# Half-width products for two of three hidden taps, shared statistics of two layernorms, and an FFN one row later, in a row LSTM with a token RNN

## The chip, the cores and the metric

One core of a Trainium2 chip runs the kernel. The metric is device time in microseconds (us), the median of three runs. Before the change it is 2052.6 us (2052.18 to 2053.15).

## The reference, cut to what matters

The input x has 16 images, 128 channels, 64 rows (H) and 64 columns (W), in float32. Two residual blocks follow each other.

```
# 1. row LSTM over H, on the layernorm of x over channels
z_is = conv(ln(x), W_is masked to taps 0 and 1 of 3 along W) + b_is      # 4 x 128 channels
for each row:                                                            # sequential, 64 rows
    z = z_row + conv(h, W_ss, 3 taps along W, zero padding) + b_ss
    i, f, o = sigmoid(z[0:3]);  g = tanh(z[3])
    c = f * c + i * g;   h = o * tanh(c)
x1 = x + h
# 2. token RNN over all 4096 tokens (row by row), on the layernorm of each token
Wx = batchnorm_over_all_tokens(ln(x1) @ W.T)
y_t = sigmoid(Wx_t + y_(t-1) @ V.T)
out = x1 + y
```

## The kernel before, in words

Every product with fp32 accuracy is made from three fp16 products: high weights with high data, high weights with low data, low weights with high data. A tensor that goes to TensorE is therefore scaled, cast to its high part (ACT), and its low part is the scaled tensor less the high part (POOL or DVE).

Stage one runs over the 64 rows. All five engines have their own program, a function `row` called for each row in a fixed order (`rows`, L194), and semaphores are all that ties them together. The instructions of one engine run in program order. A row has 16 images x 64 columns = 1024 elements per channel, split in two groups of 8 images, each of 512 elements laid out by column, so that one column is eight neighbouring elements. TensorE (PE) works in eight slots a row: group 0, gates g, i, f, o (k = 0 to 3), then group 1. Slot 4g + k makes one gate of one group in one PSUM bank, `gate_ps[k]`.

The two taps of the input convolution share work between the columns of a pair. `shared` (L345) makes a half-width product of the even columns with the sum of the two taps' weights, into `s_ps[k % 2]`, three products of 256 columns; ACT's `copy` (L527) writes it into both columns of each pair in the gate's bank; `gate` (L355) adds six products of 256 columns for the differences between columns (`xa`), and then nine of 512 columns for the three taps of h. `shared` for slot s is issued after slot s - 2. The result goes through ACT (tanh for g, L539, sigmoids for i, f and o, L544) and DVE (`gate_i`, `gate_f`, `gate_o`, L746 to L767): `ig`, `fc`, `c`, tanh of c on ACT (L555), h = o * tanh(c) in the bank of gate o (L758), its high part on ACT (L562) and its low part on DVE (L760), and x1 = x + h (L767).

Around this, in the iteration of row r:
- LN1 (layernorm of x): DVE takes the statistics of row r + 2 from a transposed load (`block_stats`, L729, and five small operations in `token_stats`, L737 to L743), POOL the power -1/2 on 8 elements (`root`, L609), SP stores the 8 KB and reads them back to all partitions as 1 MB (`spread_stats`, L263 and L267), POOL normalizes row r + 1 (L614, L616) and takes two half-row differences (L624, L625), ACT and POOL split them (L491, L497, L638, L643).
- LN2 (layernorm of x1): PE transposes row r - 1 ahead of slots 2 and 3 (`to_tokens`, L382), DVE, POOL and SP do the same as for LN1 with their own statistics, root and store. POOL normalizes row r - 1 at the end of its iteration.
- FFN: ACT and POOL split the normalized row r - 2 (`yn`, L485 and L635), PE multiplies it ahead of slots 4 and 6 in the bank `q_ps` (`ffn_half`, L393), ACT evacuates it (L525), DVE takes its batchnorm statistics (L772) and SP stores it (L250, L256).

Stage two, the token RNN, starts when stage one has ended and runs to the end.

These lines of `row` give ACT's order of one row:

```
copy(r,0,1); gate_h(r-1,1); gate_g(r,0); copy(r,0,2); cast yn; gate_i(r,0); copy(r,0,3)
cast xe; gate_f(r,0); copy(r,1,0); cast xa; gate_c(r,0); gate_o(r,0); copy(r,1,1)
gate_h(r,0); gate_g(r,1); copy(r,1,2); evacuate 0; gate_i(r,1); copy(r,1,3)
gate_f(r,1); copy(r+1,0,0); evacuate 1; gate_c(r,1); gate_o(r,1)
```

Of the kernel before, what the change touches and what calls it, by code (L numbers as in the profile page):

```python
# [34 lines left out]
G = 2  # L35
# [6 lines left out]
MATRICES = TAPS + 1  # L42
X_FIRST, X_LAST, X_SUM, H_FIRST = 0, 1, 2, 3
# [17 lines left out]
PREP_MOST, PREP_SCALES = 4, 8  # L61
# [29 lines left out]
def build(nc, x_d, xt_d, wis_d, wss_d, bis_d, bss_d, wf_d, v_d, gamma_d, beta_d, out_d, force_exact=False):  # L91
    x1_d = nc.dram_tensor("x1_scratch", (C, SLICES, H, SC), F32, kind="Internal").ap()
    wx_d = nc.dram_tensor("wx_scratch", (C, SLICES, H, SC), F32, kind="Internal").ap()
    st_d = {ln: nc.dram_tensor(f"stats{ln}_scratch", (H, 2 * ROW), F32, kind="Internal").ap() for ln in (1, 2)}
    ctx = ExitStack()
    with ctx:
# [8 lines left out]
        def carve(size, dt=F32, of="slices"):  # L105
# [11 lines left out]
        xa = [[carve(2 * G * HALF, F16).rearrange("c (a n) -> c a n", a=2) for _ in range(2)] for _ in range(2)]  # L117
        assert SLOT <= taken["slices"]
        padded = carve(G * (GB + N)).rearrange("c (g n) -> c g n", g=G)
        normed = {1: padded[:, :, GB:], 2: carve(ROW)}  # L120
        even = padded[:, :, GB:].rearrange("c g (j q b) -> c g j q b", q=2, b=GB)[:, :, :, 0, :]
        odd = padded[:, :, GB:].rearrange("c g (j q b) -> c g j q b", q=2, b=GB)[:, :, :, 1, :]
        odd_before = padded[:, :, 0:N].rearrange("c g (j q b) -> c g j q b", q=2, b=GB)[:, :, :, 0, :]
        diffs = carve(2 * G * HALF).rearrange("c (a n) -> c a n", a=2)
# [3 lines left out]
        hs = [carve(ROW + 2 * G * GB, F16).rearrange("c (g n) -> c g n", g=G) for _ in range(2)]  # L128
# [3 lines left out]
        token = {ln: carve(2 * BLOCKS).rearrange("c (s i) -> c s i", s=2) for ln in (1, 2)}  # L132
        spread, within, var = ({ln: carve(BLOCKS) for ln in (1, 2)} for _ in range(3))
        halves = carve(BLOCKS)
# [10 lines left out]
        cells = carve(5 * N, F32, "extra")  # L145
        cell = [cells[:, g * N:(g + 1) * N] for g in range(G)]
        gg = cells[:, 2 * N:3 * N]
        tc = [cells[:, (3 + g) * N:(4 + g) * N] for g in range(G)]
# [24 lines left out]
        stats_done, stats_step, var_done, rs_done, st_out, bc_in, centred, normed_done, nhi_done, nlo_done = (  # L173
            {ln: sem(f"{name}{ln}") for ln in (1, 2)} for name in (
                "stats", "stats_step", "var", "rs", "st_out", "bc_in", "centred", "normed", "nhi", "nlo"))
# [18 lines left out]
        def rows(engine, row):  # L194


            def one(t):
                row(Row(t // PERIOD, t % PERIOD), stats1=t + 2 < H, ln1=0 <= t + 1 < H, gates=0 <= t < H,
                    ln2=0 <= t - 1 < H, ffn=0 <= t - 2 < H, t=t)
            for t in range(-2, PERIOD):  # L200
                one(t)
            with engine.Fori(1, H // PERIOD - 1) as i:
                for p in range(PERIOD):
                    row(Row(i, p), stats1=True, ln1=True, gates=True, ln2=True, ffn=True, t=None)
            for t in range(H - PERIOD, H + 2):
                one(t)
# [27 lines left out]
        def _(sp):  # L234
# [24 lines left out]
            def spread_stats(r, ln, t):  # L259

                sp.wait_ge(rs_done[ln], r.count(1, 1))
                row = st_d[ln][bass.ds(r.count(1), 1), :]
                sp.dma_start(row.rearrange("r (s c i) -> c (r s) i", s=2, i=BLOCKS), token[ln]).then_inc(st_out[ln], 16)  # L263
                sp.wait_ge(st_out[ln], r.count(16, 16))
                if t is None or t >= 1:
                    sp.wait_ge(normed_done[ln], r.count(1))
                sp.dma_start(bc[ln].rearrange("c s n -> c (s n)"),  # L267
                             row.rearrange("r n -> (r n)").partition_broadcast(C)).then_inc(bc_in[ln], 16)
# [7 lines left out]
            load_x(Row(0, 0), 0)  # L276

            def row(r, stats1, ln1, gates, ln2, ffn, t):
                if t is None or t + 3 < H:
                    load_x(r + 3, None if t is None else t + 3)  # L280
                if ln2:
# [6 lines left out]
                if t == H + 1:  # L288
                    sp.wait_ge(wx_out[0], 16 * (H - 1))
                    load_slice(0, 0, H - 1, early_in)  # L290
                if ln2:
                    spread_stats(r + -1, 2, None if t is None else t - 1)
                if ffn:
                    store_wx(r + -2, 0)
                if stats1:
                    spread_stats(r + 2, 1, None if t is None else t + 2)
                if t is None or t + 3 < H:
                    load_xt(r + 3, None if t is None else t + 3)
                if ffn:
                    store_wx(r + -2, 1)  # L300
# [9 lines left out]
            for ws in range(FIRST_KEPT):  # L310
# [6 lines left out]
                load_slice(ws, 0 if ws else H - 1, H, slice_in)  # L317
# [16 lines left out]
        def _(pe):  # L334
# [3 lines left out]
            for k in range(4):  # L338
                nc.tensor.matmul(gate_ps[k][:, :], hs[0][:, 0, 0:C], hs[0][:, 0, 0:N], start=True, stop=True)
# [4 lines left out]

            def shared(r, g, k, t):  # L345

                if k == 0 and g == 0:
                    pe.wait_ge(nlo_done[1], r.count(1, 1))
                cols = slice(g * HALF, (g + 1) * HALF)
                parts = triple(X_SUM, GATE_ROWS[k], *(xe[r.p][j][:, cols] for j in range(2)))  # L350
                for n, (w, v) in enumerate(parts):
                    last = nc.tensor.matmul(s_ps[k % 2][:, 0:HALF], w, v, start=(n == 0), stop=(n == len(parts) - 1))  # L352
                last.then_inc(sum_done, 1)

            def gate(r, g, k, t):  # L355
                pe.wait_ge(copy_done, r.count(8, 4 * g + k + 1))
                row = GATE_ROWS[k]
                cols = slice(g * HALF, (g + 1) * HALF)
                by_pair = gate_ps[k][:, :].rearrange("c (j q b) -> c q j b", q=2, b=GB)
                steps = []  # L360
                for a, tap in enumerate((X_FIRST, X_LAST)):
# [534 lines left out]
```

## Time and profile before

| | before |
|---|---|
| median of the runs, us | 2052.6 |
| profiled execution: its time / its span, us | 2054.5 / 2052.8 |
| PE busy, us (share of the span) | 1805.3 (88%) |
| DVE busy | 1243.5 (61%) |
| ACT busy | 1160.7 (57%) |
| POOL busy | 1328.7 (65%) |
| chain of work that ended last: PE, DVE, issue, DMA, POOL, ACT | 60%, 17%, 6%, 5%, 4%, 4% |
| mean granted clock of TensorE | 0.967 |

The busy time of an engine is the time in which it executes an instruction; waiting for a semaphore is not busy. The chain of work that ended last is followed back from the last instruction to what released each step. Stage one fills about 1780 us of the span.

### The profile page before, as it was taken

Reading aid. Unit: us, or ns where it says so; the run is one execution under the profiler, and the core shown is the slowest. Engines: PE = TensorE matmul, PEld = TensorE weight load, DVE = VectorE, ACT = ScalarE, POOL = GpSimd, SP = SyncE. Lnnn points to the kernel's source line nnn. Section 1 sums busy time; section 2 is a strip of 40 time slices with the busy share of each in tenths; the row PEclk is TensorE's granted clock in tenths of the full one; section 3 lists DMA queues with packets and bytes.
Section 4 is the critical chain, followed back from the end, with each engine's and each line's share of the span. In section 5 each row is a group of like instructions: output and inputs, shape, how many; then the busy total and the mean of one; then the engine's idle time right before and its main releaser. Section 6 shows DMA issues by size and latency. Waiting matters only on the chain.

```text
span 2052.8 us, 34233 instructions
## 1 busy us (share of the span) xinstructions
PE 1805.3 (88%) x10796; PEld 1109.3 (54%) x10796; DVE 1243.5 (61%) x2976; ACT 1160.7 (57%) x1986; POOL 1328.7 (65%) x720
## 2 busy tenths in 40 slices
PE   1999999999999999999999999999999999767770
PEld 1555555555555555555555555555555555456660
DVE  4655666656566666665666665665666666467680
ACT  2565555555655555556555555565555555457670
POOL 4676777777777777777777777777777777310110
PEclk9999999999999999999999999999999999879895
DMA  3465555555655556566555565566555554478999
GB/s 141 144 193 172 175 176 178 187 171 192 192 182 170 173 174 192 168 190 192 184 169 174 173 192 171 188 192 191 169 170 172 189 180 149 125 281 196 216 208 198
DMA packets 317569, 372.05 MB, mean 181 GB/s; under 512 B 45920, under 2 KB 267488, under 8 KB 300512
## 3 DMA queue, kind: packets, MB, share of 16 engines
q1 hardware_dynamic: 299872, 336.64, 51.1%
q0 software_dynamic: 16512, 33.55, 9.0%
q10 hardware_dynamic: 1152, 1.45, 0.2%
q8 instruction: 17, 0.28, 0.1%
q14 instruction: 16, 0.13, 0.0%
HBM read 223.75 MB, written 135.27 MB: 175 GB/s over the span
## 4 chain that ended last, share of the span: by engine, by line
PE 60%; DVE 17%; issue 6%; DMA 5%; POOL 4%; ACT 4%; DVEq 0%; ACTq 0%; POOLq 0%; SPq 0%
PE gate_ps L371 45%; PE s_ps L352 6%; DVE slices L740 5%; PE gate_ps L418 4%; DVE slices L729 3%; PE p_ps L382 3%; ACT gate_ps L544 2%; PE q_ps L393 2%; DVE extra L754 2%; DVE extra L753 2%; DVE slices L737 2%; DMA out<-slices 2%; DMA slices<-stats_scratch 2%; ACT gate_ps L533 1%; POOL slices L616 1%
## 5 line engine op out<-in xcount | busy, mean ns | idle before, releaser
L371 PE MATMUL gate_ps<-slices 128*128 128x512 f16 (+1 forms) x7608 | 1402.0, 337 | 40.9 <-ACT gate_ps L533 40.7
L371 PEld LDWEIGHTS gate_ps<-slices 128*128 128x128 f16 x7608 | 740.6, 98 | 547.4 <-ACT gate_ps L533 59.5
L614 POOL TENSOR_TENSOR slices<-slices 128x1024 f32<-128x1024 f32 x128 | 302.0, 2360 | 201.5 <-DMA slices<-stats_scratch 194.3
L544 ACT ACTIVATE gate_ps<-gate_ps,extra 128x512 f32<-128x512 f32 x384 | 286.7, 747 | 214.9 <-PE gate_ps L371 211.2
L609 POOL TENSOR_TENSOR slices<-slices 128x8 f32<-128x8 f32 x128 | 209.5, 1636 | 259.2 <-DVE slices L743 253.9
L616 POOL TENSOR_TENSOR slices<-slices 128x1024 f32<-128x1024 f32 x128 | 301.7, 2357 | 10.0
L729 DVE BATCH_NORM_STATS2 slices<-p_ps 128x6 f32<-128x128 f32 x512 | 114.0, 285 | 319.3 <-PE p_ps L382 319.3
L533 ACT COPY gate_ps<-s_ps 128x512 f32<-128x512 f32 x512 | 286.3, 559 | 3.2 <-PE s_ps L352 3.2
L352 PE MATMUL s_ps<-slices 128*128 128x256 f16 x1536 | 253.6, 275 | 31.5 <-POOL slices L643 31.5
L352 PEld LDWEIGHTS s_ps<-slices 128*128 128x128 f16 x1536 | 151.2, 98 | 157.9 <-issue 32.4
L555 ACT ACTIVATE extra<-extra 128x512 f32<-128x512 f32 x128 | 80.7, 630 | 242.7 <-DVE extra L754 242.7
L758 DVE TENSOR_TENSOR gate_ps<-gate_ps,extra 128x512 f32<-128x512 f32 x128 | 89.5, 700 | 145.2 <-ACT gate_ps L544 145.2
L393 PE MATMUL q_ps<-slices,extra 128*128 128x512 f16 x384 | 107.0, 388 | 74.8 <-POOL slices L635 73.2
L753 DVE TENSOR_TENSOR extra<-gate_ps,extra 128x512 f32<-128x512 f32 x128 | 87.7, 685 | 100.4 <-ACT gate_ps L544 100.3
L635 POOL TENSOR_TENSOR slices<-slices 128x1024 f16<-128x1024 f32 x64 | 137.2, 2144 | 9.5 <-ACT slices L485 9.5
L760 DVE SCALAR_TENSOR_TENSOR slices<-gate_ps,slices 128x512 f16<-128x512 f32 x128 | 88.5, 692 | 84.9 <-ACT slices L562 84.9
L823 DVE SCALAR_TENSOR_TENSOR gate_ps<-slices,extra,gate_ps 128x208 f32<-128x208 f32 (+1 forms) x300 | 116.2, 438 | 37.1 <-DMA slices<-wx_scratch 20.4
L643 POOL TENSOR_TENSOR slices<-slices 128x1024 f16<-128x1024 f32 x64 | 135.9, 2124 | 0.1
L418 PE MATMUL gate_ps<-slices,extra 128*128 (+1 forms) x504 | 111.5, 363 | 24.8 <-ACT slices L585 22.8
L539 ACT ACTIVATE extra<-gate_ps,extra 128x512 f32<-128x512 f32 x128 | 99.3, 776 | 53.4 <-PE gate_ps L371 53.4
L740 DVE SCALAR_TENSOR_TENSOR slices<-slices 128x8 f32<-128x8 f32 x128 | 123.2, 963 | 4.4
L668 POOL DMA_DIRECT2D out<-slices x8 | 17.0, 2243 | 162.7 <-ACT slices L585 111.9
(81 smaller groups left out, 1791.7 us busy)
## 6 DMA issues: line engine op xcount, KB each, us to landing
slices<-stats_scratch SPq DMA_DIRECT2D x128, 1024.0 KB, 5.1
slices<-xt SPq DMA_DIRECT2D x64, 512.0 KB, 6.5
slices<-x SPq DMA_DIRECT2D x64, 512.0 KB, 5.0
out<-slices SPq DMA_DIRECT2D x64, 512.0 KB, 6.0
x_scratch<-slices SPq DMA_DIRECT2D x64, 512.0 KB, 6.7
wx_scratch<-slices SPq DMA_DIRECT2D x128, 256.0 KB, 5.2
out<-slices POOLq DMA_DIRECT2D x8, 4096.0 KB, 45.3
slices<-wx_scratch SPq DMA_DIRECT2D x4, 4096.0 KB, 12.7
```

The lines of the kernel that those rows point to most:

```text
L352: last = nc.tensor.matmul(s_ps[k % 2][:, 0:HALF], w, v, start=(n == 0), stop=(n == len(parts) - 1))
L371: last = nc.tensor.matmul(out, w, v, start=False, stop=(n == len(steps) - 1), skip_group_check=True)
L393: last = nc.tensor.matmul(q_ps[:, :], w, v, start=(n == 0), stop=(n == len(parts) - 1))
L418: nc.tensor.matmul(by_row(z_ps[q][:, 0:y.shape[1] * B]), v_sb, y, start=True, stop=True).then_inc(vy_done[q], 1)
L533: nc.scalar.copy(gate_ps[k][:, :].rearrange("c (j q b) -> c j q b", q=2, b=GB), pairs).then_inc(copy_done, 1)
L544: nc.scalar.activation(gate_ps[k][:, :], gate_ps[k][:, :], ACT.Sigmoid, bias=bias[:, b:b + 1], scale=unscale[:, b:b + 1]).then_inc(done, 1)
L609: nc.gpsimd.tensor_tensor(token[ln][:, 0, :], var[ln], halves, ALU.pow).then_inc(rs_done[ln], 1)
L614: nc.gpsimd.tensor_tensor(normed[ln], shape(src), shape(bc[ln][:, 1, :]), ALU.subtract).then_inc(centred[ln], 1)
L616: nc.gpsimd.tensor_tensor(normed[ln], normed[ln], shape(bc[ln][:, 0, :]), ALU.mult).then_inc(normed_done[ln], 1)
L635: nc.gpsimd.tensor_tensor(yn[1], normed[2], yn[0], ALU.subtract).then_inc(nlo_done[2], 1)
L729: ins = nc.vector.bn_stats(parts[ln][:, first + i, :], src[:, i * C:(i + 1) * C])
L740: nc.vector.scalar_tensor_tensor(token[ln][:, 1, :], spread[ln], -0.5, mean[0], ALU.mult, ALU.add)
```

## The change

TensorE's share for the taps of h is built in the way of the input taps. With h0, h1, h2 the three taps' weights and an even column 2j, the products are: (h0 + h1) with the columns at the shared place, half width, into `s_ps` beside the input's; -h0 and h1 with differences of h between neighbouring columns, half width each; and h2 with h itself, half width twice. All gate products have 256 columns, and their moving operand is read as every other column (runs of eight elements). The differences of h are taken by DVE in PSUM, in `q_ps`, which the FFN uses too; for this ACT copies h in fp32 from PSUM to SBUF (into `tc`), casts h from there, and casts the difference (`gate_d`), and DVE makes its low part. On the input side one full-width difference row replaces the two halves. The statistics of both layernorms go through one root of 16 elements and one store; `bn_aggr` replaces the small operations. The FFN and the normalize of LN2 run one row later, ahead of slots 2 and 3, and the pipeline has an iteration more at each end. The diff, cut to its core:

```diff
@@ helpers and setup
-MATRICES = TAPS + 1
+MATRICES = TAPS + 2                      # X0 X1 X01 H0 H1 H2 H01
+        shared_row = carve(ROW)          # normed[2] and diffs share it
+        hs = [carve(G * (N + 2 * GB), F16)...];  hd = [carve(G * N, F16)...]
+        shifted = [cells[:, (3 + g) * N + g * GB:(4 + g) * N + (g + 1) * GB] for g in range(G)]
+        tc = [shifted[g][:, GB:] for g in range(G)]
@@ sync
-                if ln2:
-                    spread_stats(r + -1, 2, ...)
-                if ffn:
-                    store_wx(r + -2, 0)
-                if stats1:
-                    spread_stats(r + 2, 1, ...)
-                load_xt(r + 3, ...)
-                if ffn:
-                    store_wx(r + -2, 1)
+                if ffn:
+                    store_wx(r + -3, 0)
+                    store_wx(r + -3, 1)
+                if spread1 or tokens:
+                    store_stats(r)                 # waits rs_done; one store of both, waits for it
+                if tokens:
+                    spread_stats(r, 2, r + -1, ...)
+                if spread1:
+                    spread_stats(r, 1, r + 2, ...)
+                load_xt(r + 4, ...)
@@ tensor: shared
-                    pe.wait_ge(nlo_done[1], r.count(1, 1))
+                    pe.wait_ge(nlo_done[1], r.count(2, 2))
+                if k == 0 and t != 0:
+                    pe.wait_ge(hlo_done, r.count(2, g - 1))
+                if t != 0:
+                    parts += triple(H01, GATE_ROWS[k], *(pairs(hs[j][:, g, 0:N], 0) for j in range(2)))
@@ tensor: gate
-                    for tap in range(HT):
-                        steps += [(gate_ps[k][:, :], w, v) for w, v in
-                                  triple(H_FIRST + tap, row, *(hs[j][:, g, tap * GB:tap * GB + N] for j in range(2)))]
+                    for q, m in enumerate((H0, H1)):
+                        steps += [(q, w, v) for w, v in triple(m, row, *(pairs(hd[j][:, g], q) for j in range(2)))]
+                    steps += [(0, w, v) for w, v in triple(H2, row, *(pairs(hs[j][:, g, 0:N], 1) for j in range(2)))]
+                    steps += [(1, w, v) for w, v in triple(H2, row, *(pairs(hs[j][:, g, 2 * GB:], 0) for j in range(2)))]
                     if k == 0 and n == 6:
-                        pe.wait_ge(hlo_done, r.count(2, g - 1))
+                        pe.wait_ge(hdlo_done, r.count(2, g - 1))
+                    if n == 12 and half_way:
+                        half_way()
@@ tensor: ffn_half and row
+                    pe.wait_ge(hdlo_done, r.count(2, 6) if t is None or t + 3 < H else 2 * H)
-                    if ln2 and slot in (2, 3):
-                        to_tokens(r + -1, slot - 2, ...)
-                    if ffn and slot in (4, 6):
-                        ffn_half(r + -2, (slot - 4) // 2, ...)
+                    if ffn and slot in (2, 3):
+                        ffn_half(r + -3, slot - 2, ...)
+                    if tokens and slot == 2:
+                        to_tokens(before, 0, t1)   # half 1 half way through slot 2's gate
@@ scalar: order of one row after
+  copy(r,0,1); gate_h(r-1,1); gate_g(r,0); copy(r,0,2); gate_d(r-1,1); gate_i(r,0); copy(r,0,3)
+  evacuate 0; cast yn (waits ffn_done of all earlier rows); gate_f(r,0); copy(r,1,0); evacuate 1
+  cast xe; gate_c(r,0); gate_o(r,0); copy(r,1,1); gate_h(r,0); gate_g(r,1); copy(r,1,2)
+  cast xd (waits diff_done); gate_d(r,0); gate_i(r,1); copy(r,1,3); gate_f(r,1); copy(r+1,0,0)
+  gate_c(r,1); gate_o(r,1)
@@ scalar: gate_d, gate_h
+                act.wait_ge(hd_done, r.count(2, g + 1))
+                nc.scalar.activation(hd[0][:, g], q_ps[:, :], ACT.Copy, scale=OPERAND_SCALE).then_inc(hdhi_done, 1)
-                nc.scalar.activation(hs[0][:, g, GB:GB + N], gate_ps[3][:, :], ACT.Copy, scale=OPERAND_SCALE)
+                nc.scalar.copy(tc[g], gate_ps[3][:, :]).then_inc(h32_done, 1)
+                act.wait_ge(h32_done, r.count(2, g + 1))
+                nc.scalar.activation(hs[0][:, g, 0:N], tc[g], ACT.Copy, scale=OPERAND_SCALE).then_inc(hhi_done, 1)
@@ gpsimd: root and order of one row after
-                nc.gpsimd.tensor_tensor(token[ln][:, 0, :], var[ln], halves, ALU.pow).then_inc(rs_done[ln], 1)
+                nc.gpsimd.tensor_tensor(token[:, :, 0, :], var, halves, ALU.pow).then_inc(rs_done, 1)
+  normalize LN2 (r-2); normalize LN1 (r+1); low part of yn; root; differences; low part of xe; low part of xd
@@ vector: token_stats, after the wait for the store
-                nc.vector.tensor_tensor(spread[ln], mean[0], mean[1], ALU.subtract)
-                ... (four scalar_tensor_tensor)
+                nc.vector.memset(small[:, 60:61], 0.0)
+                for i in range(BLOCKS):
+                    ins = nc.vector.bn_aggr(moments[ln][:, i, :], parts[ln][:, i, :])
+                step(ins, moments_done[ln], r.count(1, 1))
+                nc.vector.tensor_copy(token[:, ln - 1, 1, :], moments[ln][:, :, 0])
+                nc.vector.tensor_scalar(var[:, ln - 1, :], moments[ln][:, :, 1], ..., ALU.mult, ALU.add)
@@ vector: gate_o
                 nc.vector.tensor_tensor(gate_ps[3][:, :], gate_ps[3][:, :], tc[g], ALU.mult).then_inc(h_done, 1)
+                dve.wait_ge(h32_done, r.count(2, g + 1))
+                if t is None or t + g >= 3:
+                    dve.wait_ge(ev_done, r.count(2, -4))
+                nc.vector.tensor_tensor(q_ps[:, :], gate_ps[3][:, :], shifted[g][:, 0:N], ALU.subtract).then_inc(hd_done, 1)
                 ... (low part of h, x1)
+                dve.wait_ge(hdhi_done, r.count(2, g + 1))
+                nc.vector.scalar_tensor_tensor(hd[1][:, g], q_ps[:, :], OPERAND_SCALE, hd[0][:, g], ALU.mult,
+                                               ALU.subtract).then_inc(hdlo_done, 1)
@@ vector: order of one row after
+  block stats LN2; gate_i(r,0); block stats and token_stats LN2; gate_f(r,0); bn_half 0, 1; gate_o(r,0)
+  block stats and token_stats LN1 (r+3); gate_i(r,1); gate_f(r,1); gate_o(r,1)
```

## Rows read from the trace of the kernel before

**Rows 1.** Windows: stretch, its length, busy of PE, PEld, DVE, ACT, POOL (count), clock, DMA.
```profile
200.00:1000.00 800.00, 758.62 (x4632) 451.03 (x4630) 493.62 (x1168) 464.93 (x733) 599.11 (x323) 1.00 0.58 182
```

**Rows 2.** Timeline of PE: start us, duration, operation, count [idle before it <-releaser].
```profile
59.72 2.76 PE L371 MATMUL gate_ps<-slices 128*128 128x256 f16 x15
...
1003.38 0.82 PE L393 MATMUL q_ps<-slices,extra 128*128 128x512 f16 x3 [0.86 <-POOL slices L635]
...
1007.62 2.77 PE L371 MATMUL gate_ps<-slices 128*128 128x256 f16 x15 [0.50 <-ACT gate_ps L533]
...
1014.13 2.76 PE L371 MATMUL gate_ps<-slices 128*128 128x256 f16 x15
...
1017.06 2.76 PE L371 MATMUL gate_ps<-slices 128*128 128x256 f16 x15
...
1022.91 0.60 PE L382 MATMUL p_ps<-extra,slices 128*128 128x128 f32 x4
...
1755.24 2.76 PE L371 MATMUL gate_ps<-slices 128*128 128x256 f16 x15
```

**Rows 3.** Timeline of ACT and DVE around h of group 0.
```profile
1005.82 0.63 ACT L555 ACTIVATE extra<-extra 128x512 f32<-128x512 f32 x1 [3.53 <-DVE extra L754]
...
1006.36 0.73 ACT L544 ACTIVATE gate_ps<-gate_ps,extra 128x512 f32<-128x512 f32 x1
...
1007.02 0.55 ACT L533 COPY gate_ps<-s_ps 128x512 f32<-128x512 f32 x1
1007.12 0.70 DVE L758 TENSOR_TENSOR gate_ps<-gate_ps,extra 128x512 f32<-128x512 f32 x1 [1.34 <-ACT gate_ps L544]
...
1007.86 0.60 ACT L562 ACTIVATE slices<-gate_ps 128x512 f16<-128x512 f32 x1 [0.29 <-DVE gate_ps L758]
...
1009.69 1.63 DVE L729 BATCH_NORM_STATS2 slices<-slices 128x6 f32<-128x128 f32 x8
```

**Rows 4.** Groups by line and form, 800 to 1000 us: busy us, mean ns | idle before.
```profile
L614 POOL TENSOR_TENSOR slices<-slices 128x1024 f32<-128x1024 f32 x15 | 35.4, 2358 | 20.1 <-DMA slices<-stats_scratch 20.1
...
L635 POOL TENSOR_TENSOR slices<-slices 128x1024 f16<-128x1024 f32 x7 | 15.0, 2138 | 0.0
...
L539 ACT ACTIVATE extra<-gate_ps,extra 128x512 f32<-128x512 f32 x15 | 11.6, 776 | 6.5 <-PE gate_ps L371 6.5
...
L485 ACT CAST slices<-slices 128x1024 f16<-128x1024 f32 x8 | 8.3, 1041 | 0.0
```

**Rows 5.** Timeline of POOL and SP: root, store, broadcast and normalize; a root of one element.
```profile
1012.18 1.64 POOL L609 TENSOR_TENSOR slices<-slices 128x8 f32<-128x8 f32 x1 [3.91 <-DVE slices L743]
...
1014.00 0.41 SPq L263 DMA_DIRECT2D stats_scratch<-slices  x1
...
1015.61 0.38 SPq L267 DMA_DIRECT2D slices<-stats_scratch  x1
...
1021.19 2.36 POOL L614 TENSOR_TENSOR slices<-slices 128x1024 f32<-128x1024 f32 x1 [2.62 <-DMA slices<-stats_scratch]
...
1815.63 0.55 POOL L657 TENSOR_TENSOR extra<-extra 128x1 f32<-128x1 f32 x1 [9.14 <-DVE extra L811]
```

**Rows 6.** Timeline of DVE's small operations beside POOL, and of them alone.
```profile
1001.17 2.15 POOL L635 TENSOR_TENSOR slices<-slices 128x1024 f16<-128x1024 f32 x1
...
1001.36 1.99 DVE L740 SCALAR_TENSOR_TENSOR slices<-slices 128x8 f32<-128x8 f32 x1
...
1011.65 0.17 DVE L740 SCALAR_TENSOR_TENSOR slices<-slices 128x8 f32<-128x8 f32 x1
1011.74 0.16 DVE L741 SCALAR_TENSOR_TENSOR slices<-slices 128x8 f32<-128x8 f32 x1
```

**Rows 7.** Timeline of the start and the end of stage one.
```profile
36.67 1.44 PE L352 MATMUL s_ps<-slices 128*128 128x256 f16 x6 [31.50 <-POOL slices L643]
...
1780.53 0.73 ACT L544 ACTIVATE gate_ps<-gate_ps,extra 128x512 f32<-128x512 f32 x1
...
1811.74 3.62 DVE L810 BATCH_NORM_AGGREGATE extra<-extra 128x2 f32<-128x768 f32 x1
```

More of the change, by code:

```diff
@@ L203, in rows @@
                 for p in range(PERIOD):
-                    row(Row(i, p), stats1=True, ln1=True, gates=True, ln2=True, ffn=True, t=None)
-            for t in range(H - PERIOD, H + 2):
+                    row(Row(i, p), stats1=True, spread1=True, ln1=True, gates=True, tokens=True, ln2=True, ffn=True, t=None)
+            for t in range(H - PERIOD, H + 3):
                 one(t)
@@ L466, in split_weights_hi, with row @@
                 nc.scalar.activation(wf[0], raw_f, ACT.Copy, scale=rescale[:, 4:5]).then_inc(split_hi, 1)
-            def row(r, stats1, ln1, gates, ln2, ffn, t):
-                ahead, before, done = r + 1, r + -1, r + -2
-                if t == -1:
+            def row(r, stats1, spread1, ln1, gates, tokens, ln2, ffn, t):
+                ahead, before, two, done = r + 1, r + -1, r + -2, r + -3
+                t1, t3 = (None if t is None else t - d for d in (1, 3))
+                if t == -2:
                     split_weights_hi()
@@ L488, in row @@
                     copy(r, 0, 3, t)
+                if ffn:
+                    evacuate(done, 0, t3)
+                if ln2:
+                    act.wait_ge(normed_done[2], two.count(1, 1))
+                    if t is None or t >= 3:
+                        act.wait_ge(ffn_done, two.count(2))
+                    nc.scalar.copy(yn[0], normed[2]).then_inc(nhi_done[2], 1)
+                if gates:
+                    gate_f(r, 0)
+                    copy(r, 1, 0, t)
+                if ffn:
+                    evacuate(done, 1, t3)
                 if ln1:
@@ L505, in row @@
                     copy(r, 1, 2, t)
-                if ffn:
-                    evacuate(done, 0, t)
+                if ln1:
+                    act.wait_ge(diff_done, ahead.count(1, 1))
+                    nc.scalar.copy(xd[ahead.p][0], diffs).then_inc(nhi_done[1], 1)
                 if gates:
+                    gate_d(r, 0)
                     gate_i(r, 1)
@@ L629, in row @@
+            def row(r, stats1, spread1, ln1, gates, tokens, ln2, ffn, t):
+                ahead, before, two = r + 1, r + -1, r + -2
+                if ln2:
+                    pool.wait_ge(nlo_done[1], r.count(2, 2) if t is None or t < H else 2 * H)
+                    normalize(two, 2, x1[two.p])
                 if ln1:
                     pool.wait_ge(x_in[ahead.slot], ahead.fourth(16, 16))
+                    if t is not None and 0 <= t < 2:
+                        pool.wait_ge(nlo_done[1], r.count(2, 2))
```

257 lines of the change are left out of this document (130 added, 127 removed).

## The prediction, written before the changed kernel ran

> **What bounds the kernel now.** I read the busy time by stretch first. In the 800 us from 200 to 1000, PE is busy 758.6 us at a granted clock of 1.00, the 2.4 GHz level; DVE, ACT and POOL are busy 494, 465 and 599 us [rows 1]. The timeline of PE gives the pitch. Slot 0 of row 1 starts at 59.72 and slot 0 of row 63 at 1755.24 [rows 2], so a row takes 1695.52 / 62 = 27.35 us. One slot (a gate of one group) starts 2.93 us after the one before (1014.13 and 1017.06 in [rows 2]) for 6912 columns (nine products of 256, nine of 512), 2.36 columns per ns. Four transposes take 0.60 us and three FFN products 0.82 us; matmul ends carry a tail of about 0.17, so they occupy 0.44 and 0.65. A row of PE work is 8 x 2.93 + 2 x 0.44 + 2 x 0.65 = 25.6 us; 1.75 us a row are waits, of which 0.86 is the FFN's for POOL's L635 and 0.50 slot 5's for ACT's copy (at 1003.38 and 1007.62 in [rows 2]). PE bounds it, with a little of the others showing through.
>
> **What the change removes on PE.** Each slot becomes 24 products of 256 columns, 6144 in all: at 2.36 per ns 2.60 us. PE work per row falls to 8 x 2.60 + 0.88 + 1.30 = 23.0 us, 2.6 less. New here is that the moving operand is read in runs of eight fp16 with gaps of eight. No row shows such a read in fp16: at best it costs nothing, at worst the rate of the transposes, 128 columns of stepped f32 in 0.11 us, which is half. I take nothing, as the x products already run 256 columns at full rate with a gapped output.
> The Trainium skill ("PSUM — Partial Sum Buffer", Specifications (TRN2)) says that any non-contiguous pattern in PSUM slows matmuls significantly; that speaks against a change that makes every gate product gapped. The slot of today holds six such products, and its fifteen gate products take 2.76 us for 6144 columns [rows 2], where 6144 / 2.4 is 2.56 and the rest is tail: the trace disagrees. By the rule each of the six would show some extra time, and there is none.
>
> **What it adds elsewhere.** ACT per row gets two more 512-element copies for h (L562's kind, 0.60) and two for the difference (0.60), 2.4 us; DVE two subtractions and two splits (0.70 each), 2.8 us, and 16 bn_aggr in place of most of ten small operations. POOL loses one root of two. Busy shares stay under PE's. But in-order queues and the new waits close a ring from one row to the next, so I walk it. S = 0 is the end of ACT's sigmoid o of group 1. Durations: sigmoid 0.73, following operation of ACT 0.54 after a tanh's start and 0.66 after a sigmoid's, copy 0.55, DVE on 512 elements 0.70, h to fp16 0.60, 0.03 from one engine's end to the other's start, eight bn_stats of xt 1.63 [rows 3]; gate g 0.78, a cast of 1024 elements 1.04, POOL on 1024 elements 2.35, yn's low part 2.14 [rows 4]. ACT starts the next free operation some 0.08 before the last ends, as the first three of rows 3 show.
> - h on DVE 0.03 to 0.73; the new h copy 0.76 to 1.36; h to fp16 1.39 to 2.0 (the difference on DVE beside it); gate g 1.91; copy 2.57; gate_d(1), queued behind both, 3.08 to 3.68; low part of the difference on DVE to 4.40.
> - ffn_half now waits for that (it shares q_ps), before slot 2. PE: FFN 0.65, transposes 0.44, slot 2's gate products 1.95 with the second transposes 0.44 inside, shared 0.65, second FFN 0.65, tail 0.17: 9.38.
> - yn's cast on ACT waits for that second FFN half: 9.41 to 10.45. Behind it on ACT stand gate f (10.4), copy, evacuate, the even cast, gate c (12.6), o (13.2 to 13.9), h(0), its two copies (to 15.9), g(1) and a copy (to 17.0). In parallel POOL: low part of yn 2.12 to 12.6, root, differences.
> - The root now takes 16 elements. 8 take 1.64 and 1 takes 0.55 [rows 5], 0.156 an element, so 2.89; low end 1.64, if the operation's cost doesn't follow its size. I take 2.89, as two sizes are known: it ends at R = 15.44. The differences, one instruction of 1024 like L614, take 2.35: 17.76. So the xd cast waits 0.76 us for POOL and runs 17.79 to 18.83; gate_d(0) to 19.33; low part on DVE 19.36 to 20.05.
> - DVE is blocked on that last part, so block stats of xt come behind it: 19.97 to 21.61; token_stats: a memset and eight bn_aggr. One costs at least the 0.09 between two small operations [rows 6] and at most a bn_stats' 0.205; 768 elements in 3.62 us [rows 7] are 0.03 for its six, so I take 0.09. The copy starts at 22.43, scaling ends at 22.68; gate i(1) to 23.30, f and c to 24.73 (0.69, 0.69 and 0.03 between), gate c 24.76, gate o 25.30 to 26.03.
> So the row takes 26.05 us, and is no longer PE's: its 23.0 leave 3.0 idle. PE's own waits (FFN for the difference 1.0, shared of the next row for POOL's xd low part at 20.97 about 2.0) lie inside this. POOL: low parts of xe and xd to 20.97, then normalize of LN2 once its row of statistics has landed, 22.8, LN1 after it to about 6.3 of the next row, ahead of 9.4.
> Moved steps and their queues: token_stats of LN2 stays where it is on DVE, between i and f of group 0. Today L740 and its neighbours wait there for POOL (1.99 [rows 6]) and hand that on to slots 4 and 5; after, it ends near 9.4 to 10.1, when POOL idles (from 6.3 to 10.5) and gate f comes only at 11.1, so it is hidden; if that cover went, each blocked copy would put up to 2.35 into the ring. SP now issues both wx stores and the kept slices (four DMAs) ahead of the statistics; the second store needs the evacuation that ends at 12.2, so their issue has 3.2 us before R and is free within that; beyond it each us would move the landing, and the ring only after 9.4 - 6.3 = 3 us more. One store of 16 KB replaces two of 8 KB; the two broadcasts stay, one behind the other. load_xt waits for the block stats of 21.6 and has a whole row to land. What stands behind ACT's new wait for the h copy is only the h cast and gate g; behind PE's new wait for the difference, slot 2, whose 1.0 us of waiting is in the 4.40 above.
> The rest: 62 rows x (26.05 - 27.35) = -80.6. Start: measuring seven matrices, not six, and the all-reduce ahead of the first root put the first products (36.67 [rows 7]) some 7 us later, of which the wait inside row 0 absorbs about half: +3. End: from the last o sigmoid (1780.53) to the final aggregation (1811.74) [rows 7] a row more to drain: ffn and the difference ahead of the last transposes, yn's low part of row 62 ahead of the root, and 1.25 of root: +5. After 1811.74, 241 us of scan are untouched. Sum -73: 2054.5 of the profiled execution to 1981.5; it stood 1.9 above the median of 2052.6, so 1980.
>
> **Rivals.**
> *POOL's operand port stops token_stats.* L740 takes 0.17 us with POOL idle and 1.99 when POOL's L635 runs, ending with it [rows 6]. After the change token_stats of LN1 ends in a copy and a scaling from 22.43. POOL's normalize of LN2 starts when its broadcast lands: root to L614 is 7.37 us today (1012.18 + 1.64 to 1021.19 in [rows 5]), so 22.8. That is a margin of 0.1 to 0.4 us. If bn_aggr costs 0.14 or more, POOL comes first, the copy waits for L614's 2.35 and gate i(1) starts at 25.3: row 28.75, 62 x 1.40 + 8 = +95: 2148. It decides from the moment that eight bn_aggr outlast the landing. For: the narrow margin. Against: the two copies have one SBUF input, where L740 has two; and the statistics' store is twice as large, which delays the landing (store to broadcast issue is 1.61 today).
> The Trainium skill ("SBUF — State Buffer", Who interferes with whom) has copies and tensor_scalar in a 2-port mode, and operations with two SBUF inputs, wait for a whole GpSimd operation. By that rule the new pair can be stopped too; L740's row agrees for two inputs, no row shows one.
> *PE stays the bound.* If the ring is shorter than worked (ACT's and DVE's steps overlap more), the floor is 23.0 and its remaining waits: about 24: 62 x -3.35 + 8 = -200: 1853. For: today's waits are small. Against: ACT has no gap in the ring's second half but the one for POOL.
> *Gapped moving reads run slower.* At half rate 21 of 24 products cost 0.11 more, a slot 4.9, a row 41.5: +885, 2940; at a tenth slower PE's 25 still fits the ring. Against: the x products today.
> *It is no gain because ring and PE add up:* waits of 1.3 a row that I overlapped (27.35 again): 2060.
>
> **How the numbers follow.** Forecast, ring of 25.3 to 26.9 (the low end with the root at 1.64 and no blocking, the high end with 0.1 more per bn_aggr and not blocked): 0.55, its own range 1933 to 2033. Port: 0.26, partly blocked rows 2070 to 2150. PE bound: 0.09. Gapped reads: 0.04. Ring and PE add up, 2045 to 2070: 0.06. The range for 8 in 10 leaves out the gapped reads, most of the PE-bound case and the tails: 1915 to 2150. What this kernel's measurement can tell from no change is about 0.2%, 4 us. Faster by more: 0.55 + 0.09 minus a tail, 0.63. Within: 0.04. Slower: 0.33.
>
> **What would show it.** The pitch of slot 0 in PE's timeline: 26.0 right, 28.7 the port, 24 PE. A slot without waits should start 2.60 after the one before. ACT's yn cast should wait for the second FFN half (about 3 us idle), its xd cast for POOL's differences (0.8), DVE's block stats follow its wait for gate_d(0). The root should take 2.9. token_stats' copy of 0.17 means no blocking, of 2 us blocking. The forecast is wrong if PE has no idle of 2 us a row, or if the copy or scaling waits for POOL in most rows.

## The result: 3.7% slower, and the profile after

The changed kernel takes 2128.7 us (median of four runs, 2117.5 to 2133.8) against 2052.4 before: ratio 1.0366, 95% interval 1.0319 to 1.0413. The forecast was 1980 us, faster; the rival with POOL's operand port, given 0.26, named 2148 us. The runs of the kernel after spread over 16 us where those of before spread over 3, for a reason that the trace shows below.

Busy times of the page of the kernel after, by engine:

```profile
PE 1740.2 (82%) x13820; PEld 1444.4 (68%) x13820; DVE 1305.8 (61%) x4008; ACT 1285.7 (60%) x2242; POOL 1304.3 (61%) x595
...
q8 instruction: 138, 2.26, 0.4%
```

PE's busy time fell by 65 us where the span grew by 79 (2132.0 against 2052.8): TensorE has less to do and the row takes longer. The second line is the queue that loads instructions: 138 packets, where it moved 17 before; it matters below.

The pitch of a row, from the timeline of ACT, kernel after (start, duration, engine, instruction, in brackets the wait): tanh(c) (L592) of group 1 in five successive rows, those of group 0 between them left out.

```profile
1005.76 0.63 ACT L592 ACTIVATE extra<-extra 128x512 f32<-128x512 f32 x1 [4.30 <-DVE extra L804]
...
1033.96 0.63 ACT L592 ACTIVATE extra<-extra 128x512 f32<-128x512 f32 x1 [3.62 <-DVE extra L804]
...
1060.19 0.63 ACT L592 ACTIVATE extra<-extra 128x512 f32<-128x512 f32 x1 [2.12 <-DVE extra L804]
...
1092.60 0.63 ACT L592 ACTIVATE extra<-extra 128x512 f32<-128x512 f32 x1 [2.24 <-DVE extra L804]
...
1119.52 0.63 ACT L592 ACTIVATE extra<-extra 128x512 f32<-128x512 f32 x1 [2.13 <-DVE extra L804]
```

Rows of 28.20, 26.23, 32.41 and 26.92 us. Over the stage the 63 pitches average 28.24, against 27.28 before by the same operation. Three kinds stand side by side: 26.2 to 27.1 (the forecast's ring was 26.05), 28 to 29, and one of 31.4 to 33.3 in each four.

**The rows of 28 us.** Timeline of the kernel after, at the end of token_stats of LN1 in two neighbouring rows; DVE and POOL:

```profile
1029.37 2.34 POOL L655 TENSOR_TENSOR slices<-slices 128x1024 f32<-128x1024 f32 x1 [1.06 <-DMA slices<-stats_scratch]
...
1029.59 2.14 DVE L791 COPY slices<-slices 128x8 f32<-128x8 f32 x1
...
1057.80 0.17 DVE L791 COPY slices<-slices 128x8 f32<-128x8 f32 x1
1057.88 0.16 DVE L792 TENSOR_SCALAR slices<-slices 128x8 f32<-128x8 f32 x1
...
1058.76 2.35 POOL L655 TENSOR_TENSOR slices<-slices 128x1024 f32<-128x1024 f32 x1 [2.25 <-DMA slices<-stats_scratch]
```

In the first row POOL's normalize started 0.22 us ahead of DVE's copy of eight elements, and the copy lasted 2.14 us, to the end of POOL's instruction. In the next row the landing came later, the copy took 0.17. This is what L740 did in [rows 6], now with one operand. By the Trainium skill ("SBUF — State Buffer", Who interferes with whom) such a copy can take a second pair of ports that it shares with GpSimd, and whichever of the two comes second waits for the whole instruction of the first: the trace agrees.

It is a race decided by tenths of a microsecond. From 100 us to the end of the loop the copy starts 6.9 to 7.2 us after the root's end, and the broadcast lands, and POOL starts, 6.1 to 8.8 us after it. In 26 of the 61 rows from 100 us on the copy (22 rows) or the scaling behind it (4 rows) stood behind POOL. The spread between runs goes with it: 11 to 17 us in the four versions that leave the race open, 2 to 6 in the six, below, that hold POOL back.

**The rows of 32 us.** Timeline of PE, kernel after, where TensorE's loop of four rows begins again:

```profile
1057.30 2.13 PE L390 MATMUL gate_ps<-slices 128*128 128x256 f16 x18
1059.27 0.82 PE L370 MATMUL s_ps<-slices 128*128 128x256 f16 x6
1064.24 4.02 PE L390 MATMUL gate_ps<-slices 128*128 128x256 f16 x18 [4.16 <-issue]
1068.05 1.49 PE L370 MATMUL s_ps<-slices 128*128 128x256 f16 x6
```

PE stands for 4.16 us with nothing that it waits for ("issue"), and the slot behind it takes 4.02 us for what takes 2.13 elsewhere. Windows of the kernel after (length, busy of PE, PEld, DVE, ACT, POOL, granted clock, DMA) show why:

```profile
1064.20:1068.00 3.80, 3.76 (x18) 2.70 (x19) 0.60 (x2) 0.00 (x0) 3.72 (x2) 0.50 0.50 149
1029.40:1032.90 3.50, 3.50 (x22) 2.57 (x21) 3.36 (x7) 0.57 (x1) 3.42 (x2) 0.62 0.84 336
1056.60:1060.00 3.40, 3.36 (x30) 2.86 (x30) 3.19 (x17) 0.58 (x2) 1.25 (x1) 1.00 1.01 419
1033.30:1036.00 2.70, 2.70 (x27) 2.43 (x25) 1.33 (x2) 1.75 (x3) 2.70 (x2) 1.00 0.00 0
```

After the pause of 4.16 us TensorE was granted 0.50, the 1.2 GHz level, for the whole slot. The second line is slot 7 behind an ordinary pause, the wait of 2.00 us for POOL's low part of xd: 0.62 on average, a part of it at the 1.2 GHz level. The third is the same place a row later, behind a wait of 2.00 us too: it kept 1.00. The last line is a slot 4 us behind the start of the second, back at 2.4 GHz. A slow slot 7 can only lengthen the row behind it. Here the row behind the slow one still took 26.23, as the tanh(c) from which it is counted had itself just been held up by the port; what such a slot costs is seen where nothing else delays a row, in the version with both edits below.

### The profile page after: what moved, and what is told of

Its sections match the earlier page's. It is cut to its first block, busy times and chain, and to the rows that moved or that the text cites. A ratio compares the mean times of both kernels' runs of the same rounds, so it can differ in the third digit from the quotient of the medians.

```text
span 2132.0 us, 41766 instructions
## 1 busy us (share of the span) xinstructions
PE 1740.2 (82%) x13820; PEld 1444.4 (68%) x13820; DVE 1305.8 (61%) x4008; ACT 1285.7 (60%) x2242; POOL 1304.3 (61%) x595
## 4 chain that ended last, share of the span: by engine, by line
POOL 35%; issue 33%; DMA 18%; PE 8%; DVE 2%; ACT 1%; POOLq 0%; SPq 0%; ACTq 0%; DVEq 0%
POOL slices L655 13%; POOL slices L657 10%; DMA slices<-stats_scratch 10%; POOL slices L650 7%; DMA stats_scratch<-slices 5%; PE gate_ps L447 3%; PE gate_ps L390 2%; DMA out<-slices 2%; POOL slices L667 2%; POOL slices L691 2%; PE s_ps L370 1%; POOL slices L688 1%; DVE gate_ps L880 1%; POOL slices L682 1%; PE p_ps L447 1%
## 5 line engine op out<-in xcount | busy, mean ns | idle before, releaser
L390 PE MATMUL gate_ps<-slices 128*128 128x256 f16 x9120 | 1165.8, 284 | 66.5 <-issue 48.5
L390 PEld LDWEIGHTS gate_ps<-slices 128*128 128x128 f16 x9120 | 917.6, 102 | 239.5 <-issue 52.1
L370 PE MATMUL s_ps<-slices 128*128 128x256 f16 x3048 | 433.4, 280 | 168.0 <-POOL slices L691 167.9
L370 PEld LDWEIGHTS s_ps<-slices 128*128 128x128 f16 x3048 | 301.6, 101 | 227.6 <-issue 174.1
L655 POOL TENSOR_TENSOR slices<-slices 128x1024 f32<-128x1024 f32 x128 | 302.0, 2359 | 127.1 <-DMA slices<-stats_scratch 127.0
L657 POOL TENSOR_TENSOR slices<-slices 128x1024 f32<-128x1024 f32 x128 | 302.2, 2361 | 10.0
L824 DVE SCALAR_TENSOR_TENSOR slices<-q_ps,slices 128x512 f16<-128x512 f32 x128 | 88.5, 692 | 230.6 <-ACT slices L553 230.6
L650 POOL TENSOR_TENSOR slices<-slices 128x16 f32<-128x16 f32 x67 | 195.2, 2913 | 16.5 <-DVE slices L792 9.7
L522 ACT CAST slices<-slices 128x1024 f16<-128x1024 f32 x64 | 67.0, 1046 | 223.1 <-PE q_ps L414 211.0
L592 ACT ACTIVATE extra<-extra 128x512 f32<-128x512 f32 x128 | 81.4, 636 | 183.1 <-DVE extra L804 182.9
L414 PE MATMUL q_ps<-slices,extra 128*128 128x512 f16 x384 | 107.6, 390 | 57.9 <-issue 32.9
L667 POOL TENSOR_TENSOR slices<-slices 128x1024 f32<-128x1024 f32 x64 | 150.6, 2353 | 0.0
L812 DVE TENSOR_TENSOR q_ps<-gate_ps,extra 128x512 f32<-128x512 f32 x128 | 89.5, 700 | 83.5 <-ACT extra L599 83.5
```

The lines of the kernel that those rows point to most:

```text
L370: last = nc.tensor.matmul(s_ps[k % 2][:, 0:HALF].rearrange("c (j b) -> c j b", b=GB), w, v, start=(n == 0), stop=(n == len(parts) - 1))
L390: last = nc.tensor.matmul(pairs(gate_ps[k][:, :], q), w, v, start=False, stop=(n == len(steps) - 1), skip_group_check=True)
L650: nc.gpsimd.tensor_tensor(token[:, :, 0, :], var, halves, ALU.pow).then_inc(rs_done, 1)
L655: nc.gpsimd.tensor_tensor(normed[ln], shape(src), shape(bc[ln][:, 1, :]), ALU.subtract).then_inc(centred[ln], 1)
L657: nc.gpsimd.tensor_tensor(normed[ln], normed[ln], shape(bc[ln][:, 0, :]), ALU.mult).then_inc(normed_done[ln], 1)
L667: nc.gpsimd.tensor_tensor(diffs.rearrange("c (g n) -> c g n", g=G), padded[:, :, GB:], padded[:, :, 0:N], ALU.subtract).then_inc(diff_done, 1)
```

## The experiments

Ratios are to the kernel before, with 95% intervals.

**POOL held behind token_stats.** One added wait, ahead of the normalize of LN2:

```diff
+                    if spread1:
+                        pool.wait_ge(var_done[1], r.count(1, 3))
```

> The changed kernel, with POOL held ahead of the normalize of LN2 until DVE's token_stats of LN1 is done. Theory port: the copy or the scaling in token_stats stands behind POOL's first normalize operation (2.1 to 2.3 us) in about half of the rows; with POOL behind it both take 0.17 and rows of 28.3 to 28.9 us become 26.2, while the one long row in four (32 us) stays: 14 iterations of four rows less about 5 us each, about 2055 us. Rival ring: the rows are long for another reason (the ring sums to more than worked, or the clock), and the hold only adds to POOL's path: 2128 or slower.

Measured: 2094.8 us, ratio 1.0209 (1.0192 to 1.0226), 34 less than the changed kernel. The rows of 28 are gone, and no copy of LN1 takes over 0.17; three of four rows take 26.2 to 27.1, the fourth 30.0 to 32.5. The direction is theory port's, the size less than half of the 74 us expected: rows settle at 27.1 more often than at 26.2.

**TensorE's loop of two rows.** The same rows on PE, in a loop with half the body:

```diff
-            with engine.Fori(1, H // PERIOD - 1) as i:
-                for p in range(PERIOD):
+            with engine.Fori(PERIOD // period, (H - PERIOD) // period) as i:
+                for p in range(period):
-            rows(pe, row)
+            rows(pe, row, 2)
```

> The changed kernel, with TensorE's loop of four rows made a loop of two (half the instructions in its body, same work). Theory fetch: once per iteration TensorE stands for 4.2 us with nothing that it waits for, since its loop body of 1664 instructions (1264 before) has to be fetched again; with 832 the stall and the half clock after it go, the long row of 32 us becomes 26 to 28: 2050 to 2075 us, and the instruction queue moves about as few packets as before (17, not 138). Rival: the stall belongs to every jump back whatever the body, so twice as many iterations cost twice as much: about 2195 us.

(Counted from the trace, the body is 1648 matmuls and weight loads and half of it 824; the 1664 and 832 of the expectations are slips.) Measured: 2084.0 us, ratio 1.0164 (1.0137 to 1.0190), 45 less, though outside the 2050 to 2075 expected. No row is over 29.4 us and the instruction queue moves 18 packets. The rival (each jump costs) falls.

**Both.**

> Both edits at once. Theory port plus fetch: every row takes the ring's 26.2 us: 2128.7 less 14 x (115.6 - 105.0), about 1980 us. Rival: the two hide one another or a further wait comes up in their place: above 2030 us.

Measured: 2029.1 us, ratio 0.9887 (0.9870 to 0.9903): now faster than before. It lies between the 1980 expected and the rival's 2030. The two together are worth 100 us, more than 34 + 45. The traces show where the difference comes from: with the loop of two alone the port stopped DVE in 35 of the 61 rows, with the loop of four in 26, so the short loop lost about 20 us of its gain to the port. All rows of the loop lie between 26.2 and 27.2; over the stage the average is 26.54. It is 49 us over the forecast. Timeline of PE in this kernel, slot 7 of two rows, the first followed by a row of 26.3 us, the second by one of 26.9:

```profile
967.60 0.83 PE L370 MATMUL s_ps<-slices 128*128 128x256 f16 x6 [2.01 <-POOL slices L693]
968.26 2.13 PE L390 MATMUL gate_ps<-slices 128*128 128x256 f16 x18
...
1020.90 0.83 PE L370 MATMUL s_ps<-slices 128*128 128x256 f16 x6 [1.95 <-POOL slices L693]
1021.57 3.51 PE L390 MATMUL gate_ps<-slices 128*128 128x256 f16 x18
1024.88 1.14 PE L370 MATMUL s_ps<-slices 128*128 128x256 f16 x6
1025.85 2.13 PE L390 MATMUL gate_ps<-slices 128*128 128x256 f16 x18
```

After the same wait of 2 us slot 7 takes 2.13 us at a granted clock of 1.00, or 3.51 with a part at the low one, and the slots behind it, and with them the first FFN half of the next row, come later than the ring would have them. The two go together without exception, in all 58 rows from row 2 to the end of the loop. In 23 of them slot 7 and the shared products ahead of it took 2.79 us, and the row behind 26.2 to 26.5. In the other 35 they took 4.0 to 4.5, and the row behind 26.9 to 27.2.

**The kernel before, with TensorE's loop of eight rows** (the edit of the loop above, with 8):

> The kernel before, with TensorE's loop of four rows made a loop of eight (2528 instructions in the body, same work). Theory fetch: the body is now too long and TensorE stalls some 4 us at each jump back, 6 times, and loses a little more to the clock: 25 to 40 us slower than before, 2080 to 2090 us. Rival: the length of the body is without effect on the kernel before: 2052 us.

Measured: 2051.5 us, ratio 0.9997 (0.9987 to 1.0007): no effect, the theory's prediction failed. The instruction queue did move 92 packets in place of 17. PE's waits for "issue" at the gate products, 300 to 1500 us (total, times, longest), in this kernel and in the changed one:

```profile
q8 instruction: 92, 1.51, 0.3%
```
```profile
PE gate_ps L371 <- issue: 3.0, 4, 0.9
```
```profile
PE gate_ps L390 <- issue: 36.1, 10, 4.4
```

So a body that is fetched again doesn't by itself stall PE for long: 0.9 us at most here, and 2.7 to 4.4 at each of ten jumps in the changed kernel. A reading that fits both is that the fetch is hidden where PE still has a queue of work as the sequencer jumps, and open where the sequencer itself was just held by a semaphore; that was not tested.

**The root ahead of the low part of yn** (on top of both), in POOL's row. In the last rows, where the loop drains, POOL also gets a wait for the low part of yn of the row before, here and in the other versions with this move; the diff leaves it out:

```diff
+                if spread1 or tokens:
+                    root(r, spread1, tokens)
                 if ln2:
                     pool.wait_ge(nhi_done[2], two.count(1, 1))
                     ... (low part of yn)
-                if spread1 or tokens:
-                    root(r, spread1, tokens)
```

> POOL held and TensorE's loop of two as before, and POOL's root moved ahead of the low part of yn (into the time in which POOL waits for ACT's yn cast). Theory ring: the differences end about 1 us earlier, ACT's xd cast no longer waits (0.8 us a row), the low part of xd ends 0.8 earlier and TensorE waits that much less: rows of 25.4 to 26.0 us in place of 26.7: 1965 to 1985 us. Rival: the ring doesn't run through POOL's root and differences: 2029 us as without the move.

Measured: 1947.8 us, ratio 0.9488 (0.9471 to 0.9505), beyond the expectation. All rows of the loop take 25.3 to 25.7, and ACT's xd cast no longer waits for POOL. The chain of waits of this kernel runs over the ring as it was worked out, without its part on POOL: h, its copies, g, the difference, FFN and transposes on PE, second FFN half, then ACT's casts and gates:

```profile
1014.02 0.53 ACT slices L553
1014.58 0.70 DVE slices L828
1015.28 0.23 issue
1015.50 0.82 PE q_ps L414 x3
1016.32 0.44 PE p_ps L402 x4
1016.76 1.31 PE gate_ps L390 x12
1018.07 0.45 PE p_ps L402 x4
1018.52 0.66 PE gate_ps L390 x6
1019.17 0.66 PE s_ps L370 x6
1019.83 0.66 PE q_ps L414 x3
1020.57 0.08 ACT slices L522
```

(Start, length, what; L553 and L828 split the difference of h, L414 is the FFN, L522 the yn cast.) What is gained beyond the expectation goes with the clock: 35 rows of 0.74 us more are 26 us, an estimate from the rows of the version with both edits. Windows from 500 to 1500 us, the version with both edits first, this one second:

```profile
500.00:1500.00 1000.00, 916.39 (x7698) 769.94 (x7695) 632.63 (x2088) 668.66 (x1085) 743.62 (x336) 0.96 0.55 183
```
```profile
500.00:1500.00 1000.00, 925.32 (x8087) 785.52 (x8085) 664.43 (x2190) 693.39 (x1141) 785.53 (x355) 1.00 0.58 193
```

With the root out of the way PE waits 1.1 us for the low part of xd in place of 2.0, and the granted clock stays at 1.00.

**The yn cast later on ACT** (on top of both, root where the change had it): moved from ahead of gate f of group 0 to behind its tanh(c).

> POOL held and TensorE's loop of two as before, and ACT's yn cast moved from ahead of gate f of group 0 to behind tanh of c of group 0. Theory ring: gate f comes some 2 us earlier, but the yn cast 1.5 us later, and with the root behind it on POOL the differences end at 19.3 in place of 17.8; ACT's xd cast waits for them, and the ring closes through POOL: rows longer by 0.8 to 1.6 us, 2080 to 2130 us. Rival: the ring is ACT's alone (gate f waits for the second FFN half): rows shorter by 1 to 2 us, 1905 to 1965 us.

Measured: 2170.3 us, ratio 1.0578 (1.0559 to 1.0597), in the theory's direction and 40 us beyond its range. Waits of this kernel, 300 to 1500 us (total, times, longest):

```profile
PE s_ps L370 <- POOL slices L694: 158.9, 41, 4.1
ACT slices L541 <- POOL slices L668: 147.0, 41, 3.6
```

ACT's xd cast waits 3.6 us a row for POOL's differences and PE up to 4.1 for the low part of xd. The ring closes through POOL, as theory ring had it. The rows are 28 to 30 us where 27.5 to 28.3 were expected; the granted clock from 500 to 1500 us is 0.93, against 0.96 with both edits, so the clock probably adds to it.

**Both moves.**

> Both moves at once. Theory ring: with the root done ahead of time, the later yn cast delays nothing, and gate f, c and o of group 0 come 1.3 us earlier: rows of 24.2 to 25.0 us, 1890 to 1940 us, faster than the kernel before by 5 to 8%. Rival: a further wait (TensorE at half clock, the next statistics) holds it at 25.5 or more: above 1970 us.

Measured: 1949.0 us, ratio 0.9492 (0.9475 to 0.9509): no better than the root alone. The theory's 1890 to 1940 fails, and the rival's "above 1970" isn't met either; a further wait does hold the rows, at 25.3 to 25.9. The chain of waits of this kernel shows it (start, length, what):

```profile
1019.12 0.46 PE p_ps L402 x4
...
1020.64 0.56 DVE slices L794 x7
...
1021.61 2.90 POOL slices L651
1024.51 2.10 POOL slices L689
...
1026.75 2.35 POOL slices L668
```

After the transposes on PE (L402) come DVE's token_stats of LN2 (L794), POOL's root (L651), the low part of yn (L689) and the differences (L668), and ACT's xd cast waits for them, 0.9 us a row. With gate f earlier, the ring closes through the statistics of LN2, one of the two things that the rival named.

**TensorE's rows written out in a line** (the changed kernel, PE without a loop):

> The changed kernel with TensorE's 64 rows written out in a line, without a loop (nothing else changed). Theory jump: the stall of 4.2 us comes only where the sequencer jumps back to instructions that have left its buffer; in a line they are fetched ahead, so no stall, and the time is that of the loop of two: 2075 to 2095 us, with hundreds of kB more in the instruction queue. Rival: each fetch costs such a stall where the body doesn't fit: 2200 us or more.

Measured: 2061.8 us, ratio 1.0041 (1.0022 to 1.0061), somewhat under the expected range of 2075 to 2095. The port stopped DVE in 28 rows, against 35 with the loop of two. No row is over 29.3 us, though every instruction comes through the queue:

```profile
q8 instruction: 105, 1.72, 0.3%
```

Instructions that follow in a line were fetched in time; only behind the jump back did PE stand.

**The loop of four on the best version.**

> As the version with the root moved ahead of the low part of yn, but with TensorE's loop of four rows again (1664 instructions in the body). Theory jump: the stall of about 4 us and its half clock come back once in four rows; 14 iterations of 4 to 5 us: 1948 + 60, 2000 to 2015 us. Rival: the stall needed the long wait of 2.0 us for POOL's low part of xd, now 1.1 us, and is mostly covered: 1955 to 1980 us.

Measured: 2004.3 us, ratio 0.9754 (0.9738 to 0.9771), 56.5 more than with the loop of two, and inside the expected range. (This and the next version ran on another chip, where the kernel before took 2053.8; by the ratios the two differences are 55 and 103 us.) Thirteen rows, as many as there are jumps back, take 29.7 to 31.8, nearly all others of the loop 25.3: 4.3 us for each jump. The rival, that the stand needs a wait of 2.0 us before it, falls: with 1.1 us PE stood for 3.2 to 4.2.

**The best version without the hold.**

> As the version with the root moved ahead of the low part of yn (loop of two), but without the hold of POOL. The statistics land before POOL has ended the low part of xd, so POOL's normalize of LN2 starts right behind that, ahead of token_stats' copy in every row. Theory port: the copy or scaling waits for POOL's instruction (up to 2.35 us) in every row: rows of 26.0 to 27.7 us in place of 25.4, with no short ones: 1985 to 2090 us. Rival: without the hold POOL is merely earlier and nothing waits: 1940 to 1950 us.

Measured: 2052.5 us, ratio 0.9989 (0.9975 to 1.0003), 104.7 more than with the hold, and inside the expected range. The copy or the scaling of LN1 stood behind POOL in 56 of 61 rows, not in all. Groups of DVE, 72 us to the end of the stage, of this version first, of the one with the hold second:

```profile
L793 DVE COPY slices<-slices 128x8 f32<-128x8 f32 x124 | 115.6, 932 | 4.2
L794 DVE TENSOR_SCALAR slices<-slices 128x8 f32<-128x8 f32 x124 | 35.3, 285 | 0.0
```
```profile
L795 DVE COPY slices<-slices 128x8 f32<-128x8 f32 x122 | 20.9, 172 | 4.2
L796 DVE TENSOR_SCALAR slices<-slices 128x8 f32<-128x8 f32 x122 | 20.1, 165 | 0.0
```

The same copy of eight elements means 932 ns without the hold and 172 with it; half of the 124 are those of LN2, which nothing blocks. The two lines differ by 110 us, about the 105 of the runs.

## Why the prediction was wrong

- *PE's work.* Right: a slot's 18 gate products take 2.13 us with the tail and slots follow each other at 2.61 to 2.64 (forecast 2.60), where 2.93 stood in [rows 2]. The gapped moving operand costs nothing, so the rival of slow gapped reads falls. The Trainium skill ("PSUM — Partial Sum Buffer", Specifications (TRN2)) has any non-contiguous pattern in PSUM slow matmuls significantly. Here the measurement decides against it, for runs of eight elements: 18 of a slot's 24 products write with gaps, and the slot takes 2.62 us for 6144 columns, the rate of before.
- *The ring.* Its mechanism and nearly its size were right: rows without blocking, jump or low clock take 26.24 against 26.05. The root of 16 elements takes 2.90 (forecast 2.89) and seven bn_aggr 0.54, so under 0.09 each (0.09); ACT's yn cast waits 3.4 for the second FFN half, its xd cast 0.8 for POOL.
- *The port: the step that failed first.* The race was noticed and given 0.26, but the forecast placed the landing behind the copy in every row. The term that missed is the landing, taken as one number, 7.37 us after the root [rows 5]. It spreads from 6.1 to 8.8, on both sides of the copy's start at 6.9 to 7.2 (worked out: 6.99). In the row shown above the root ended at 1022.71 and the broadcast had landed at 1029.37: 6.66. The larger store did take longer (1.98 from store to broadcast issue, against 1.61), but the broadcast landed 4.5 us after its issue, where 5.6 passed in [rows 5]. The bn_aggr took the low bound and the race was still lost, in 26 of 61 rows. Its price as worked (2.7 a row) fits the rows that it hit, 28.0 to 29.2. It costs 55 us (the loop of two against both edits); 34 with the loop of four. So the rival's 2148 is near 2129 partly by luck: it blocked every row and had nothing for the loop, and the kernel with the port alone (loop of two) takes 2084.
- *TensorE's loop: missing from the forecast.* The change takes the loop body from 1264 to 1648 matmuls and weight loads, and the prediction had no term and no rival for what a longer body costs. Undoing that alone gives 45 us back, with the hold 66, on the best version 56. Neither this nor the port turned the sign by itself: with either undone alone the kernel is still slower than before (2084 and 2095), with both it is faster (2029).
- *The low clock: missing too.* The prediction worked out the wait of 2.0 us for xd's low part and set it down as harmless, since it lay off the ring. It is what precedes the fall of the granted clock (from 1.00 to 0.62; 0.50 behind the longer pause of the jump) in some rows and not in others, and rows of 27.1 stand beside rows of 26.2. In the version with both edits each of the 35 long rows follows a slow slot 7 and none of the 23 short ones does, with the same work and the same wait ahead. In the version with the root first (wait 1.1, clock 1.00) there are no such rows. The clock wasn't changed by itself, so this is a strong reading and not a cause shown by an experiment. What made the clock fall behind one wait of 2 us and not behind another stays open.
- *Start and end.* Forecast 8 us, measured 19: the tanh(c) of row 0 comes 11 later (72.1 against 61.1) and from the last tanh(c) to the kernel's end it takes 8 more (280.8 against 272.8). Timeline of POOL and PE, kernel after:

```profile
19.59 0.40 POOL L694 PARTITION_ALL_REDUCE extra<-extra  x1 [17.99 <-DVE extra L756]
26.80 2.95 POOL L650 TENSOR_TENSOR slices<-slices 128x16 f32<-128x16 f32 x1 [6.81 <-issue]
...
51.84 1.44 PE L370 MATMUL s_ps<-slices 128*128 128x256 f16 x6 [46.30 <-POOL slices L691]
```

  The all-reduce is followed by 6.8 us in which POOL does nothing (7.2 before). The change put the first root behind it, which before ran ahead of it; the first products came 15.2 us later than in [rows 7], not 7.
- *The sum.* 1980 forecast; with hold and short loop, which take out the two large misses, 2029. Of these 49, 34 are the rows: their average fell from 27.28 to 26.54, 47 us over the stage, where 81 were forecast. 13 are the start and end, which cost 21 in this version and not 8. The hold and the loop account for the 100 us from there to 2129.

The experiments' best version (loop of two, POOL held, root ahead of yn's low part) is 5.1% faster than the kernel before. The idea of the change holds; two side effects, a race decided by tenths of a microsecond and a loop body some hundred instructions longer, had turned it.

## What to carry to other kernels

A margin of a few tenths between a small DVE operation and a long GpSimd one is no margin: order the two with a wait, which here lengthened no row (26.2 us at best with it and without) and is worth 34 to 105 us. When products get narrower, count instructions as well as columns: the body of a loop that has just grown is worth a test with half its length. And a wait of TensorE that lies off the critical ring need not be free: look at the granted clock behind it.

## What the runs showed of the hardware that was not expected

- A DVE copy and a DVE scaling of 8 elements with one SBUF operand each wait for a running POOL tensor operation (2.14 and up to 2.34 us, alone 0.17).
- TensorE stands 2.7 to 4.4 us at the jump back of a loop of 1648 matmuls and weight loads, not at one of 824, not in straight code; in the kernel before it stood 0.9 at most at one of 2528, though its instructions were fetched again. Why not longer stays open.
- A broadcast of 1 MB lands 6.1 to 8.8 us after the root before it in the changed kernel, so a single row's figure doesn't settle a race.
- The granted clock behind a pause of TensorE: 0.50 after 4.16 us, 0.62 in one row and 1.00 in the next after 2.00 us, and with both edits low in 35 of 58 rows after 1.94 to 2.02 us; with waits of 1.1 us it was 1.00 from 500 to 1500 us. What decides at 2.00 us stays open.
- The pow of POOL costs by size: 0.55, 1.64 and 2.90 us for 1, 8 and 16 elements a partition.
